# Two tiles gated two steps later, and the last first product of a feed-forward pipeline moved ahead of two second products

**Profile.** One profiled execution on the slowest core, in us unless ns is written; L12 is line 12 of the kernel. 1 busy time (PEld: TensorE's weight loads), 2 busy tenths in 40 slices (PEclk: granted clock), 3 DMA queues, 4 the chain that ended last, 5 costly groups with the idle time before them and its releaser, 6 DMA issues.

```text
span 152.5 us, 2322 instructions; the slowest of 8 cores (151.3 to 152.5 us)
## 1 busy us (share of the span) xinstructions
PE 142.1 (93%) x824; PEld 114.1 (75%) x824; DVE 94.3 (62%) x268; ACT 70.7 (46%) x154; POOL 42.0 (28%) x71
## 2 busy tenths in 40 slices
PE   2997799999999999999999999999999999899980
PEld 2995443689325989894898998888898998699850
DVE  2889894699997799999689667242241121611153
ACT  3385605988607587643176486432123223232210
POOL 2370964000410495453035530000000077000011
PEclk9999998899998999988999999999999999999999
DMA  6899999999999994894430000000000500300004
GB/s 128 218 291 308 338 331 337 350 306 291 322 350 320 359 308 113 238 230 150 63 74 0 4 0 0 0 0 4 0 0 1 62 11 0 127 12 0 0 0 138
DMA packets 6539, 22.07 MB, mean 145 GB/s; under 512 B 768, under 2 KB 2560, under 8 KB 4736
## 3 DMA queue, kind: packets, MB, share of 16 engines
q1 hardware_dynamic: 6384, 21.80, 47.2%
q10 hardware_dynamic: 144, 0.13, 0.3%
HBM read 20.87 MB, written 1.05 MB: 144 GB/s over the span
## 4 chain that ended last, share of the span: by engine, by line
PE 39%; issue 24%; DVE 6%; POOL 6%; ACT 2%; ACTq 0%; DVEq 0%; POOLq 0%
PE bank L711 6%; PE bank L669 5%; PE bank L712 5%; PE bank L720 5%; PE bank L527 5%; PE bank L528 5%; PE bank L529 4%; POOL y L428 3%; DVE x L957 2%; PE bank L597 2%; DVE z L957 2%; POOL w_lo L431 2%; POOL row_b L425 1%; DVE h_lo L957 1%; ACT h_hi L786 1%
## 5 line engine op out<-in xcount | busy, mean ns | idle before, releaser
L957 DVE TENSOR_TENSOR h_lo<-bank,h_hi 128x256 fp32r<-128x256 f32 (+1 forms) x30 | 13.2, 439 | 39.9 <-ACT h_hi L786 39.8
L431 POOL TENSOR_TENSOR w_lo<-w_raw,w_hi 128x512 fp32r<-128x512 f32 x16 | 21.8, 1374 | 42.4 <-ACT w_hi L786 33.3
L711 PE MATMUL bank<-u_hi,w_hi 128*128 128x256 f32 (+1 forms) x120 | 32.2, 299 | 1.0 <-DVE h_lo L957 0.7
L712 PE MATMUL bank<-u_hi,w_lo 128*128 128x256 f32 (+1 forms) x120 | 31.4, 292 | 0.0
L711 PEld LDWEIGHTS bank<-u_hi,w_hi 128*128 128x128 f32 x120 | 23.1, 192 | 3.7 <-DVE h_lo L957 1.4
L527 PE MATMUL bank<-w_hi,h_hi 128*128 128x512 f32 x64 | 25.5, 398 | 0.3 <-DVE h_lo L957 0.3
L786 ACT ACTIVATE h_hi<-bank 128x256 fp32r<-128x256 f32 (+1 forms) x30 | 11.9, 398 | 29.2 <-PE bank L529 29.1
L528 PE MATMUL bank<-w_lo,h_hi 128*128 128x512 f32 x64 | 25.4, 397 | 0.0
L921 ACT ACTIVATE bank<-bank,small 128x256 f32<-128x256 f32 (+1 forms) x30 | 13.9, 463 | 24.5 <-PE bank L720 24.4
L529 PE MATMUL bank<-w_hi,h_lo 128*128 128x512 f32 x64 | 25.1, 392 | 0.0
L712 PEld LDWEIGHTS bank<-u_hi,w_lo 128*128 128x128 f32 x120 | 23.2, 193 | 1.5 <-issue 0.3
(11 more groups left out here) (163 smaller groups left out, 182.9 us busy)
## 6 DMA issues: line engine op xcount, KB each, us to landing
mod_w<-h_mod SPq DMA_DIRECT2D x7, 1024.0 KB, 19.4
w_raw<-h_w SPq DMA_DIRECT2D x7, 1024.0 KB, 19.2
prefix<-h_prefix SPq DMA_DIRECT2D x4, 256.0 KB, 4.7
x<-h_x SPq DMA_DIRECT2D x4, 256.0 KB, 11.2
w_raw<-h_w SPq DMA_DIRECT2D x2, 512.0 KB, 22.7
b_raw<-h_b SPq DMA_DIRECT2D x1, 512.0 KB, 11.1
c_nat<-h_c SPq DMA_DIRECT2D x1, 512.0 KB, 17.6
b_raw<-h_mod SPq DMA_DIRECT2D x1, 512.0 KB, 10.6
```

Source lines behind the costliest of these rows:

```text
L431: return nc.gpsimd.tensor_tensor(o, a, b, ALU.subtract)
L711: nc.tensor.matmul(hidden(step), w1_hi[g][:, k, part], u_hi[:, k, tokens(step)], start=(j == 0), stop=False)
L712: nc.tensor.matmul(hidden(step), w1_lo[g][:, k, part], u_hi[:, k, tokens(step)], start=False, stop=False)
L957: return nc.vector.tensor_tensor(o, a, b, op)
```

**Starting point.**

| | before |
|---|---|
| median of 2 runs | 154.82 us (154.06 to 155.59) |
| the profiled execution's own time | 154.32 us |
| its span on the profiled core | 152.5 us (151.3 to 152.5 over the cores) |
| PE busy | 142.1 us (93%) |
| DVE busy | 94.3 us (62%) |
| ACT busy | 70.7 us (46%) |
| POOL busy | 42.0 us (28%) |
| chain that ended last | PE 39%, issue 24%, DVE 6%, POOL 6%, ACT 2% |
| gelu on ACT, 30 instructions | 463 ns mean |
| `h_hi` copy on ACT, 30 instructions | 398 ns mean |
| `h_lo` subtraction on DVE, 30 instructions | 439 ns mean |

**Computes.**

```python
a_y = _s5(_ln(y) * (1 + scale_a) + shift_a, ...)      # linear recurrence over the tokens
y = y + gate_a * a_y
y_norm = _ln(y) * (1 + scale_c) + shift_c
y_mod = y_norm * (1 + scale_ff) + shift_ff
h = jax.nn.gelu(y_mod @ W1 + b1)                      # 512 -> 2048
ff_y = h @ W2 + b2                                    # 2048 -> 512
return y + gate_ff * ff_y
```

**Change tried.**

`GATES_AT` goes from 22 to 24, so that VectorE gates and finishes tiles 0 and 1 behind the `h_lo` of steps 24 and 25 rather than 22 and 23. On TensorE the first product of step 29 stands directly behind that of step 28, ahead of the second products of steps 26 and 27, rather than between those two. The `h_hi` and `h_lo` of step 29 are written to a slice of the `w1_hi` and `w1_lo` buffers of group 0 (no longer read by then), so that its `h_hi` copy no longer waits for `h_used`.

```diff
+        def h_slot(step):
+            hi, lo = (w1_hi[0][:, 0], w1_lo[0][:, 0]) if step == STEPS - 1 else (h_hi[:, step % LAG], h_lo[:, step % LAG])
+            return hi, lo
+
+        def h_high(step):
+            return h_slot(step)[0][:, tokens(step)]
+
+        def h_low(step):
+            return h_slot(step)[1][:, tokens(step)]
...
-        FF_MOD_AT, GATES_AT = 14, 22
+        FF_MOD_AT, GATES_AT = 14, 24
...
             for step in range(LAG, STEPS):
-                w1_high(step)
-                w1_low(step)
-                if step >= LAG:
-                    w2_products(step - LAG)
+                if step < STEPS - 1:
+                    w1_high(step)
+                    w1_low(step)
+                if step == STEPS - 2:
+                    w1_high(step + 1)
+                    w1_low(step + 1)
+                w2_products(step - LAG)
...
-                if step >= LAG:
+                if LAG <= step < STEPS - 1:
 
                     act.wait_ge(h_used, step - LAG + 1)
-                copy(h_part(h_hi, step), hidden(step)).then_inc(h_hi_done, 1)
+                copy(h_high(step), hidden(step)).then_inc(h_hi_done, 1)
...
-                low(h_part(h_lo, step), hidden(step), h_part(h_hi, step)).then_inc(h_lo_done, 1)
+                low(h_low(step), hidden(step), h_high(step)).then_inc(h_lo_done, 1)
```

More of the change, by code:

```diff
@@ L324, in hidden @@
             return bank[step % LAG][:, tokens(step)]
-        def h_part(h, step):
-            return h[:, step % LAG, tokens(step)]
+        def h_slot(step):
[5 more added lines that the diff above has]
+            return h_slot(step)[1][:, tokens(step)]
         STATES_SECOND_AT, C_SECOND_AT, NORM_SECOND_AT, TURN_SECOND_AT, INPUT_SECOND_AT = 0, 6, 6, 10, 11
-        FF_MOD_AT, GATES_AT = 14, 22
+        FF_MOD_AT, GATES_AT = 14, 24
         ff_gate_w = [b_raw[:].rearrange("p k c s -> p (k c s)")[:, 0:D], b_raw[:].rearrange("p k c s -> p (k c s)")[:, D:2 * D],
@@ L724, in w2_product @@
             def w2_product(step, i):
-                f, slot = SCHEDULE[step][2], step % LAG
+                f = SCHEDULE[step][2]
+                hi, lo = h_slot(step)
                 begins = step == (0 if i < HTILES else ALONE)
                 ends = step == (FT if i < HTILES else STEPS) - 1
-                last = product(tile_bank(i)[:], h_hi[:, slot, tile(i)], h_lo[:, slot, tile(i)], w2_hi[:, f],
+                last = product(tile_bank(i)[:], hi[:, tile(i)], lo[:, tile(i)], w2_hi[:, f],
                                w2_lo[:, f], begins, ends)
```

**Estimate beforehand.** From 124 us on TensorE bounds the kernel at a step every 2.82 us, stopping in only two places. Removing these gives 0.92 + 0.45 = 1.37 us, so 153.4 us, between 152.5 and 154.3.

**Outcome.** The edit saved 0.91% of the run time.

| | before | after |
|---|---|---|
| median | 154.69 us (27 runs, 153.7 to 158.56) | 153.08 us (28 runs, 152.51 to 154.71) |
| ratio | | 0.9909, 95% interval 0.9888 to 0.993 |
| the profiled execution's own time | 154.32 us | 153.17 us |
| its span | 152.5 us | 151.4 us |
| spans over the cores | 151.3 to 152.5 us | 150.8 to 151.4 us |

The kernel became 0.9% faster: 0.0091 x 154.69 = 1.4 us, with an interval of 1.1 to 1.7 us. TensorE's busy time is the same; what went is waiting. The ratio leaves out executions in which one half of the chip (cores 0 to 3 or 4 to 7) fell behind at a lower clock, so it is not the quotient of the two medians, while on the chip of the experiments cores 4 to 7 were granted a clock of about 0.94 against 0.98 to 0.99 in nearly all executions, so those times stand only beside the 156.14 us that the kernel before took there.

The account below looks back on a forecast made before the run.

Parts of the forecast that it names:

- The gates: VectorE's gate of tile 0 no longer waits for GpSimd's bias addition, holding back step 25's first product: 0.92 us goes.
- The last step: Of the 0.47 us TensorE loses ahead of the step-29 part, where step 29's copy waited, about 0.45 us goes.
- The room in the new order: On ScalarE step 29's copy starts near 144.75; TensorE may go on at 145.65, just when work runs out (145.62).
- The rival of a wait there: A 0.5 us wait at step 28's copy, with gates still delaying a low part: 155.2 us; no separate chance given.

**Why the prediction was right, and where a size was off.**

**The cause.** The kernel is 1.4 us faster because TensorE, which bounds it from 124 us on at one step of the feed-forward part per 2.82 us, no longer waits in two places: ahead of the first product of step 25 for a low part that stood behind the gate of tile 0 on VectorE, and ahead of the second products of the last step, 29, whose high part could not be copied before the second product of step 27 had read the shared buffer. With the gates moved alone the kernel took 155.0 us against 156.14, and the stretch from the start of step 23's first product to the start of the last product was 22.84 us on every core, up to 0.92 us shorter than before. With the new order and the own buffer for step 29 alone, the gates left where they were, it took 155.33 us, and on the core where the gate held nothing up the stretch was 22.26 us, 0.58 shorter than 22.84. Both together give 22.23 to 22.29 us on all cores.

**The gates, predicted 0.92 us: right, for the core it was read from.** VectorE works through its list in order. It waited 3.56 us at the gate of tile 0 for GpSimd's bias addition while the low part of the next step, which TensorE needed, stood behind. Two steps later the addition is done (it ended at 129.44, the gate came at 131.21) and the gate fits into VectorE's free time, as forecast. What the prediction did not say is that the term belongs to a core: some 2.6 us of that wait are free, so that the profiled core lost 0.92 us, five others 0.54 to 0.81, core 3 lost 0.20 and core 7 nothing. The core that lost most was also the slowest, and the metric is the slowest core, so the full size counted in that execution.

The prediction did not ask why the addition came so late. GpSimd had been idle, and began its part 6.1 us before the addition ended, when the row with the gate's factors had landed; on core 5 of the kernel before:

```profile
122.72 1.29 POOL L425 TENSOR_TENSOR row_b<-ff_row,row_b 128x512 f32<-128x512 f32 x1 [31.64 <-DMA ff_row<-ff_gate_row]
```

The transfer of that row had been issued at 117.20. How late the row landed also decides what a core lost: the operation began 1.56 us ahead of step 23's first product on core 5 (lost 0.92 us), 1.95 ahead on core 2 (0.54), 2.29 on core 3 (0.20) and 2.54 on core 7 (nothing). An earlier transfer would be another way to remove this wait; no run tried it.

**The last step, predicted 0.45 us: right in kind, mis-sized; it measured 0.58 us.** The prediction counted the gap between two starts (0.70 less 0.23) against what the new order leaves. It left out the restart: after the wait the second start follows the first by 0.34 us rather than 0.23, another 0.11 us, and 0.47 + 0.11 = 0.58. On core 7, which lost nothing at the gate, the stretch fell by just that, from 22.84 to 22.26 us; between the kernel with the gates alone and the one with the gates and the own buffer it was 0.61 (22.84 to 22.23).

**The room in the new order, predicted as nearly none: it was small but enough.** The prediction let the copy of step 29 start 0.95 us behind that of step 28 on ScalarE, the full lengths of a copy and a gelu and a hand-over added up, and had TensorE supplied at the moment when it runs out of work. With the first product of step 29 moved ahead, the copy of step 28 does wait for a later second product (2.44 us of idle time ahead of it, 1.00 before), and the gelu of step 29 stands behind that copy: its input was ready at 141.69, and it began at 143.46. The Trainium skill, page "PSUM — Partial Sum Buffer", section "Engine vs sequencer instructions", says that the queues of ScalarE, VectorE and GpSimd are strictly first in, first out; the trace agrees, with these 1.8 us on ScalarE and the low part behind the gate on VectorE. But the gelu began 0.28 us after the start of the copy, which lasts 0.38, and the copy of step 29 followed 0.47 us later, so the 0.95 was 0.75. TensorE's weight load could start at 144.83 and its product was due at 144.98: about 0.15 us of room rather than none. The rival of a wait there, with a time of 155.2 us, did not come true.

**What the prediction credited to the new order belongs to the slot.** It told the second gain as one of order and slot (the buffer for the high and low part of step 29) together. With the own slot, the old order and the gates moved the kernel took 154.68 us against 156.14, ratio 0.991 as for the whole change, at a stretch of 22.23 us; with the new order, the shared slot and the gates moved it took 155.17 us and 22.83 us, as with the gates alone. What had held the last step was a wait for a buffer to be read, and the new order leaves that reader where it was. The new order gains nothing here, and it spends 0.34 of the 0.55 us by which the slot has step 29's low part ready ahead of its product.

**The sum.** 1.37 us were forecast, a time of 153.4 us; 1.4 us (interval 1.1 to 1.7) and 153.08 us were measured. That the two gains agree so closely is partly luck: the last step was taken 0.13 us too small, the gate term was read from the core that lost most, and the interval could not tell 1.37 from 1.5. What comes behind the last product moved up unchanged, as forecast (4.35 to 4.7 us before and after). The two parts timed alone come to 1.14 + 0.81 = 1.95 us, more than the 1.46 us of the kernel with the gates moved and the slot in the old order. That is no sign that the parts overlap. The median of 0.81 is loosely known (runs from 155.04 to 156.35 us, a difference of the means of 0.63), and on cores 0 to 3 alone, whose slowest core took a median of 150.7 us before, 149.65 with the gates alone, 150.15 with the new order and slot alone and 149.1 with gates and slot, the parts add up: 1.05 + 0.55 = 1.6, and 1.6 together.

**What to carry to other kernels.**

When two engines pass a buffer back and forth at a fixed lag, look at the last step: nothing comes behind it, so a slot of its own, in memory that is free by then, can remove the wait for the earlier reader, here with no new order of the work. An operation that waits for another engine holds back everything behind it in its engine's list; put it where its input is known to be ready on the latest core, not on the average one, and look at what that other engine had itself been waiting for. And when such a wait is priced, take off the time that the engine had free, and count the slower restart behind it. Test the parts of a change one by one even when the whole comes out as forecast: here one of them, the new order, did nothing.

**What the runs showed of the hardware.**

The distance between the first two starts of second products behind a wait is 0.34 us rather than 0.23, on every core that waited ahead of the step-29 part (0.33 or 0.34 on the eight cores before), and the first one's own row is 0.50 us long rather than 0.39. Behind the wait at the gate, where the first products of 256 columns stand, it is 0.22 us rather than 0.12 (core 5 before, 130.75 to 130.97).

Operations on ScalarE start closer together than their rows are long: the gelu of step 29 began 0.28 us after a copy of 0.38 us.

In the kernel with the gates alone the spans of core 0 and core 5 differ by 3.5 us (149.4 and 152.9), but nothing of it arises in the stretch that the change touches. The windows view of TensorE's granted clock shows where it does; first core 0, then core 5, with the columns window, length, busy time and count of PE, PEld, DVE, ACT and POOL, granted clock, DMA share and GB/s:

```profile
30.00:60.00 30.00, 29.25 (x181) 21.38 (x180) 27.04 (x77) 19.65 (x44) 10.24 (x8) 0.98 0.95 306
60.00:90.00 30.00, 30.00 (x176) 25.15 (x175) 24.53 (x46) 16.87 (x38) 11.68 (x9) 0.97 0.29 97
...
122.20:145.00 22.80, 22.49 (x139) 19.87 (x137) 6.92 (x15) 6.21 (x15) 5.91 (x4) 1.00 0.07 24
```

```profile
30.00:60.00 30.00, 29.63 (x168) 22.16 (x167) 24.22 (x73) 18.13 (x40) 9.80 (x7) 0.86 0.93 301
60.00:90.00 30.00, 29.99 (x168) 25.21 (x167) 23.34 (x43) 15.25 (x34) 11.36 (x9) 0.89 0.32 97
...
122.20:145.00 22.80, 22.80 (x147) 20.69 (x146) 5.98 (x12) 6.66 (x16) 6.05 (x3) 1.00 0.07 24
```

Between 30 and 90 us core 5 was granted a mean of 0.86 and 0.89 of full speed with TensorE busy almost throughout, core 0 0.98 and 0.97; from 122 to 145 us both stand at 1.00, the 2.4 GHz level, and both need 22.84 us for the stretch. So a stretch counted from a fixed step tells the theories apart: where no gate is in the way it agreed within 0.06 us over the cores of each kernel, while the times of whole executions scattered by about 1 us.
